# A graph layer with a table of transformed nodes: 16 more tiles go by the head, and SyncE fetches the head's last batch row by row

## The edit

The head becomes 528 tiles (66 batches), the tiles of the table 1035. GpSimd gathers 65 batches of the head; the last batch, 8 x 128 rows of x, is fetched by SyncE with one DMA for each row, DRAM to DRAM, four rows behind each store of the table and the rest behind the last store. Its indices stay in a tile of their own. Among the table's tiles SyncE's first comes after 150 of GpSimd's instead of 58. The head's indices are turned and copied before VectorE begins to centre x, and GpSimd starts when the first 64 tiles' are there. The load of x for the ending, which followed SyncE's last row in two DMAs, becomes 13 DMAs between the rows of SyncE's last two tiles. 12 of the 13 chunks of moments are taken early, and GpSimd scales four of the 13 chunks of the ending. The windows and chunk limits follow the new counts.

```diff
+HEAD, MAIN = 528, 512
 HC = 4
+X_ROWS = 4
 HB = 8
 NRING = 8
-HEAD_ENDS = (209, 296, 362, 418, 467, HEAD)
+HEAD_ENDS = (215, 304, 373, 431, 482, HEAD)
 HEAD_NODES = (5, 6, 7, 8, 9, 9)
 SUM_NODES = 256
 HALF = 32
@@ -43,18 +45,20 @@
 REL_STEP = 1
 
 
-WIN_BLOCK = 12
-WINS = (36, 40, 46, 50, 54, 60, 64, 68, 72, 76, 82)
+WIN_BLOCK = 13
+WINS = (36, 42, 48, 52, 56, 62, 66, 72, 78, 82)
 WIN = max(WINS)
 
 
-DONE, DONE_STEP = ((176, 9), (187, 11)), 5
+DONE, DONE_STEP = ((176, 9), (187, 11), (194, 12)), 5
+POOL_SCALES = (3, 6, 9, 12)
 
 
 REGS = 32
-SP_EVERY, SP_FIRST, NSP = 50, 58, 3
+SP_EVERY, SP_FIRST, NSP = 50, 150, 3
 ACT_BATCH, ACT_REST, ACT_EPI, ACT_TILES, NACT = 14, 64, 10, 9, 3
 ACT_LATE = 30
+X_WITH, X_STEP = 2, 16
...
+    IDX_FROM = (0, 64)
...
+    moments_at = [min(t + NOH + 1, NZT - 1) for t in epi_after]
+    assert epi_after == sorted(epi_after) and epi_after[-1] < NZT and len(set(moments_at)) == EPI_EARLY
...
-            return max(0, min(NHB, int((62 + 3.05 * n - 34) / (1.28 * HB))))
+            return max(0, min(NPB, int((62 + 3.05 * n - 34) / (1.28 * HB))))
...
-                e.dma_start(to[64:GB - 1, 1, :], arr[g1 + 64 * GE:(NG - 1) * GE].rearrange("(g n) -> g n", n=GE)).then_inc(s_zin, 16)
...
+            regs = [e.alloc_register(f"sp_row{k}") for k in range(REGS)]
+
+            def fetch_x(k):
+
+                i, r = divmod(k, P)
+                if r % REGS == 0:
+                    e.load(regs, xsrc_i[EX - HB + i:EX - HB + i + 1, r:r + REGS])
+                at_row = e.snap(regs[r % REGS], min_val=0, max_val=N - 1)
+                e.dma_start(hd[NHB - 1, r:r + 1, i * F:(i + 1) * F], x[bass.ds(at_row, 1), :]).then_inc(s_hx, 16)
+
+            e.wait_ge(s_hsrc, 16 * 2)
             stored = 0
             for n, (t, h) in enumerate(STORES):
                 if n == 0:
@@ -440,8 +463,20 @@
                 rows = LAST if t == NT - 1 else P
                 e.dma_start(zview[t * P:t * P + rows, h * ZT * BANK:(h + 1) * ZT * BANK],
                             zst[0:rows, n % NZS, :, :].rearrange("p k n -> p (k n)")).then_inc(s_zst[n % NZS], 16)
-            for b in range(stored, NHB):
+                for k in range(n * X_ROWS, min((n + 1) * X_ROWS, HB * P)):
+                    fetch_x(k)
+            for b in range(stored, NPB):
                 store_head(b)
+            for k in range(len(STORES) * X_ROWS, HB * P):
+                fetch_x(k)
+            def in_runs(rows, n):
+                n0, n1, run = n * EPI, min((n + 1) * EPI, N), epi_run[n]
+                return rows[n0:n1, :].rearrange("(i j) f -> i (j f)", j=run), xoflat[0:(n1 - n0) // run, n0 // P * F:(n0 // P + run) * F]
+
+            def load_x(n):
+                rows, to = in_runs(x, n)
+                e.dma_start(to, rows).then_inc(s_xre, 16)
+
             flag = fast_path_flag(e)
             with e.If(flag < 1):
                 e.wait_ge(s_me, len(METAS))
@@ -464,6 +499,9 @@
                 e.wait_ge(s_g["clr"], 16 * (len(cuts) - 1))
                 e.dma_start(xo, accd[0:NT * P, :].rearrange("(t p) f -> p t f", p=P)).then_inc(s_g["back"], 16)
                 e.wait_ge(s_sum, 1)
+                e.wait_ge(s_hx, 16 * HB * P)
+                for n in range(NEPI):
+                    load_x(n)
             with e.Else():
                 e.wait_ge(s_ez, emptied[s_ez])
                 e.wait_ge(s_wd, 16)
@@ -473,24 +511,18 @@
                     e.dma_start(hs[:, b, :, :].rearrange("p i f -> p (i f)"), hd[b, :, :]).then_inc(s_hld[b], 16)
                 table_landed(e)
                 e.wait_ge(s_met, 3)
-                regs = [e.alloc_register(f"sp_row{k}") for k in range(REGS)]
+                loaded = 0
                 for j, t in enumerate(tiles_of_queue["sp"]):
...
+                    if j == len(tiles_of_queue["sp"]) - X_WITH:
+                        e.wait_ge(s_rel, NHK)
                     for r in range(P):
                         fetch(e, regs, t, r, sp_rows[:, j % NSP, :], s_sp[j % NSP])
-                e.wait_ge(s_rel, NHK)
-
-            table_landed(e)
-            def in_runs(rows, n):
-                n0, n1, run = n * EPI, min((n + 1) * EPI, N), epi_run[n]
-                return rows[n0:n1, :].rearrange("(i j) f -> i (j f)", j=run), xoflat[0:(n1 - n0) // run, n0 // P * F:(n0 // P + run) * F]
-
-            whole, run = (NEPI - 1) * EPI, epi_run[0]
-            e.dma_start(xoflat[:, 0:whole // P * F].rearrange("p (c r) -> p c r", c=NEPI - 1),
-                        x[0:whole, :].rearrange("(c i j) f -> i c (j f)", c=NEPI - 1, j=run)).then_inc(s_xre, 16)
-            rows, to = in_runs(x, NEPI - 1)
-            e.dma_start(to, rows).then_inc(s_xre, 16)
+                        if j >= len(tiles_of_queue["sp"]) - X_WITH and r % X_STEP == X_STEP - 1 and loaded < NEPI:
+                            load_x(loaded)
+                            loaded += 1
+                assert loaded == NEPI
...
-            e.wait_ge(s_hidx, 1)
-            for t in range(HEAD):
+            for t in range(POOL_HEAD):
+                if t in IDX_FROM:
+                    e.wait_ge(s_hidx, IDX_FROM.index(t) + 1)
                 b, i = divmod(t, HB)
...
+            e.wait_ge(s_st, 9)
+            for n in POOL_SCALES:
+                y = acc[:, n * EPI:n * EPI + epi_width[n]]
+                e.tensor_scalar(y, y, bmv[:, 6:7], bmv[:, 8:9], ALU.mult, ALU.add).then_inc(s_scp, 1)
...
+                            if n + 2 == NHB - 1:
+                                e.wait_ge(s_hx, 16 * HB * P)
                             e.dma_start(hs[:, n % 2, :, :].rearrange("p i f -> p (i f)"), hd[n + 2, :, :]).then_inc(s_hld[n % 2], 16)
...
             for n, w in enumerate(epi_width):
-                y = acc[:, n * EPI:n * EPI + w]
-                e.activation(y, y, ACT.Identity, scale=bmv[:, 6:7], bias=bmv[:, 8:9]).then_inc(s_sc, 1)
+                if n not in POOL_SCALES:
+                    y = acc[:, n * EPI:n * EPI + w]
+                    e.activation(y, y, ACT.Identity, scale=bmv[:, 6:7], bias=bmv[:, 8:9]).then_inc(s_sc, 1)
...
             e.memset(wgt_f[64:GB, 1, :], 0.0).then_inc(s_pad, 1)
-            e.wait_ge(s_hsrc, 16)
-            e.tensor_copy(hsrc_f[0:HR, :], hsrc_i[0:HR, :]).then_inc(s_hcast, 1)
+            e.wait_ge(s_hsrc, 16 * 2)
+            e.tensor_copy(hsrc_f[0:HR, :], hsrc_i[0:HR, :])
+            e.tensor_copy(xhi_f[0:EX, :], xsrc_i[:, :]).then_inc(s_hcast, 1)
+
+            def take_main(to_all, r0, r1):
+                return e.tensor_copy(to_all[:, r0 * HC:r1 * HC].rearrange("p (g i) -> p i g", i=HC),
+                                     mflat[:, 0:HC * P].rearrange("p (i g) -> p i g", i=HC)[:, :, r0:r1])
 
             def take_head(to_all):
-                return e.tensor_copy(to_all[:, 0:HEAD].rearrange("p (g i) -> p i g", i=HC),
-                                     mflat[:, 0:HC * P].rearrange("p (i g) -> p i g", i=HC)[:, :, 0:HR])
+                take_main(to_all, 0, HR)
+                return e.tensor_copy(to_all[:, MAIN:HEAD], mflat[:, HC * P:HC * P + EX])
+
+
+            e.wait_ge(s_hrow, 1)
+            take_main(idx_all, 0, IDX_FROM[1] // HC).then_inc(s_hidx, 1)
+            take_main(idx_all, IDX_FROM[1] // HC, HR)
+            e.tensor_copy(idx_all[:, MAIN:HEAD], mflat[:, HC * P:HC * P + EX]).then_inc(s_hidx, 1)
 
             def centre(c):
                 t0, t1 = c * LNT, (c + 1) * LNT
@@ -808,10 +866,11 @@
                     e.tensor_tensor(xp[0:F, c, 1, 0:w], rem[0:F, n % 2, 0:w], x2l[:, 0:w], ALU.subtract).then_inc(s_xo, 1)
 
...
-                    if n[0] == 0:
-                        e.wait_ge(s_hrow, 1)
-                        take_head(idx_all).then_inc(s_hidx, 1)
...
-            e.wait_ge(s_xre, 32)
+            e.wait_ge(s_xre, 16 * NEPI)
...
+                pools = sum(k <= n for k in POOL_SCALES)
+                if n in POOL_SCALES:
+                    e.wait_ge(s_scp, pools)
+                else:
+                    e.wait_ge(s_sc, n + 1 - pools)
```

More of the change, by code:

```diff
@@ L29 @@
 LNT = 14
-HEAD = 512
+HEAD, MAIN = 528, 512
 HC = 4
+X_ROWS = 4
 HB = 8
 NRING = 8
-HEAD_ENDS = (209, 296, 362, 418, 467, HEAD)
+HEAD_ENDS = (215, 304, 373, 431, 482, HEAD)
 HEAD_NODES = (5, 6, 7, 8, 9, 9)
@@ L75, in rgcn_kernel @@
     EH = HEAD * P
-    HR = HEAD // HC
-    NHB = HEAD // HB
+    HR, EX = MAIN // HC, HEAD - MAIN
+    NHB, POOL_HEAD = HEAD // HB, HEAD - HB
+    NPB = NHB - 1
     NHK = len(HEAD_ENDS)
@@ L81, in rgcn_kernel @@
     assert NLN + 2 == F // CLS + 1 and NT % 2 == 0 and NT % LNT == 0 and CLS * F == BANK and F == 64 and R == 2 * HALF
-    assert LE < UT * P and 2 * UT * P == GE
-    assert 64 < GB <= GA <= P and HEAD % GT == 0 and HEAD % HB == 0 and HR <= P and len(WINS) * WIN_BLOCK == NGZ
+    assert LE < UT * P and 2 * UT * P == GE and GB == 65
+    assert 64 < GB <= GA <= P and HEAD % GT == 0 and HEAD % HB == 0 and HR <= P and HB <= EX and len(WINS) * WIN_BLOCK == NGZ
     NU = GT // UT
@@ L109, in rgcn_kernel @@
```

(72 more changed lines are left out.)

## The program it belongs to

```python
h = relu(layernorm(x))                          # 12500 x 64, no affine part
W = einsum('rb,bio->rio', comp, basis)          # 64 relations, 64 x 64 each
msg = h[src] * edge_weight                      # 200000 edges, dst sorted
s = segment_sum(msg, etype * N + dst)           # per relation and node
g = relu(einsum('rni,rio->no', s, W) + bias)
y = g + relu(h @ res_w.T + res_b)
out = x + (y - mean(y)) * rsqrt(var(y) + 1e-5) * gamma + beta
```

## Where the time went without the edit

| | |
|---|---|
| median of three runs | 3123.44 us (3118.09 to 3129.12) |
| the profiled execution | 3109.45 us, its span 3107.5 us |
| TensorE busy, and its weight loads | 1688.8 us (54%), 845.3 us (27%) |
| VectorE busy | 925.3 us (30%) |
| ScalarE busy | 968.6 us (31%) |
| GpSimd busy | 1469.1 us (47%) |
| granted TensorE clock, mean | 0.652 of full speed |
| DMA traffic | 308.05 MB, mean 99 GB/s |

### One profiled run, no edit

How to read it: one execution, slowest core, us unless ns; L and a number is a source line. 1 busy time by engine, 2 the same in 40 slices (tenths; PEclk the granted TensorE clock), 3 DMA queues, 4 the chain that set the end, 5 groups by cost and what they waited for, 6 DMA issues and landing times.

```text
span 3107.5 us, 36246 instructions
## 1 busy us (share of the span) xinstructions
PE 1688.8 (54%) x6504; PEld 845.3 (27%) x6553; DVE 925.3 (30%) x3200; ACT 968.6 (31%) x2171; POOL 1469.1 (47%) x1548
## 2 busy tenths in 40 slices
PE   1467787777686554464356444654575557412122
PEld 1223233222232332242223222322232223201111
DVE  1621001200000553453325333532534425112112
ACT  1455565555572532232213222312222222000001
POOL 6455455456434553453355344544454455445430
PEclk9988798888797555555565556556565565656555
DMA  6277787677683111111111111110111111001102
GB/s 119 97 283 275 267 340 290 264 286 294 245 343 118 33 38 25 32 34 25 24 26 33 24 26 21 33 26 19 31 27 22 28 23 27 16 16 18 18 13 84
DMA packets 121905, 308.05 MB, mean 99 GB/s; under 512 B 51100, under 2 KB 51319, under 8 KB 96358
## 3 DMA queue, kind: packets, MB, share of 16 engines
q1 hardware_dynamic: 59822, 236.64, 19.5%
q0 software_dynamic: 49088, 50.36, 8.7%
q10 hardware_dynamic: 12768, 18.71, 2.2%
HBM read 79.75 MB, written 225.83 MB: 98 GB/s over the span
## 4 chain that ended last, share of the span: by engine, by line
SPq 40%; issue 33%; PE 19%; another core or an unknown queue 3%; ACT 2%; DVE 2%; DMA 1%; ACTq 0%; DVEq 0%
SPq L394 28%; PE zps L1132 18%; SPq L393 8%; SPq L392 4%; ACT zst L578 1%; DMA wp<-z_table 1%; PE zps L1088 1%; DVE shared L793 0%; ACT res L650 0%; DVE shared L803 0%; PE aps L1248 0%; PE zps L1248 0%; DVE wp L798 0%; ACTq L574 0%
## 5 line engine op out<-in xcount | busy, mean ns | idle before, releaser
L555 POOL DMA_INDIRECT shared<-z_table,idx_all x1022 | 975.2, 954 | 1144.5 <-PE aps L1248 408.3
L1132 PE MATMUL zps<-wp,res 128*128 128x512 bf16 x2303 | 596.0, 413 | 191.3 <-issue 102.5
L528 POOL DMA_INDIRECT acc<-in_x,idx_all x512 | 491.7, 960 | 415.6 <-DMA head_rows<-acc 263.3
L578 ACT ACTIVATE zst<-zps 128x512 f32<-128x512 f32 (+1 forms) x784 | 449.7, 600 | 318.2 <-PE zps L1132 194.8
L700 ACT ACTIVATE res<-res,hw 128x64 f32<-128x64 f32 x512 | 176.6, 345 | 709.5 <-issue 216.6
L1132 PEld LDWEIGHTS zps<-wp,res 128*128 128x128 bf16 x2352 | 229.8, 103 | 551.0 <-issue 202.4
L1262 PE MATMUL mps<-res 128*128 128x160 f32 (+4 forms) x684 | 358.8, 629 | 20.6 <-issue 17.0
L1009 DVE TENSOR_SCALAR shared<-iota,rel_all,wgt_all 128x36 f32<-128x36 f32 (+10 forms) x1051 | 310.0, 324 | 0.4
L1248 PE MATMUL aps<-shared 128*64 128x36 f32 (+10 forms) x1030 | 178.2, 317 | 211.2 <-issue 110.6
L1248 PE MATMUL zps<-shared 128*64 128x36 f32 (+10 forms) x1014 | 173.7, 314 | 160.4 <-issue 99.4
L1001 DVE TENSOR_TENSOR zst<-zst,mps 128x160 f32 (+4 forms) x342 | 124.9, 365 | 450.8 <-PE mps L1262 302.7
(11 more groups left out here) (152 smaller groups left out, 1003.6 us busy)
## 6 DMA issues: line engine op xcount, KB each, us to landing
z_table<-zst SPq DMA_DIRECT2D x194, 1024.0 KB
wp<-z_table SPq DMA_DIRECT2D x2560, 0.2 KB
wp<-z_table ACTq DMA_DIRECT2D x1152, 0.2 KB
head_rows<-acc SPq DMA_DIRECT2D x64, 256.0 KB
shared<-z_table,idx_all POOLq DMA_INDIRECT x1022
res<-head_rows ACTq DMA_DIRECT2D x62, 256.0 KB
acc<-in_x,idx_all POOLq DMA_INDIRECT x512
zst<-in_x SPq DMA_DIRECT2D x1, 3072.0 KB
```

The lines of the kernel that those rows point to most:

```text
L528: e.indirect_dma_start(out=ring[:, b % NRING, i, :], out_offset=None, in_=x, in_offset=bass.IndirectOffsetOnAxis(ap=idx_all[:, t:t + 1], a ...
L555: e.indirect_dma_start(out=ys[:, q % NY, :], out_offset=None, in_=table[:, :], in_offset=bass.IndirectOffsetOnAxis(ap=idx_all[:, col:col + ...
L578: e.activation(to, frm, ACT.Copy).then_inc(s_ez, 1)
L1132: last = e.matmul(to, lhsT=stationary(px, pw), rhs=moving(px, pw), start=(a == 0), stop=(a == 2))
```

## Measured

The kernel now needs 5.9% more time.

The changed kernel takes 3299.72 us (median of ten runs, 3289.87 to 3318.47), the kernel before 3116.72 us beside it. The ratio is 1.059, with a 95% interval of 1.056 to 1.062: the change costs 183 us. The profiled execution's span grew from 3107.5 to 3294.6 us, by 187 us.

A forecast was written before the change was run, and what follows sets the result against it. From the table's end to the last row the prediction took SyncE's list of work to bound the kernel; -208 + 144 + 30 + 12 - 4 = -26 us gave 3097 us, range 3030 to 3210 us.

The forecast's parts named there:

- four rows just fit between two stores: In the table: four rows cost 2.0 to 3.2 us against 2.6 us of SyncE's waiting per store; +30 us for late stores.
- The prediction's own counter-case: Rows cost 0.81 us in the table too, stores fall 0.6 us behind each (+120 us): about 3237 us; slower, chance 0.37.
- The 240 rows behind the last store: After the last store, ahead of SyncE's head loads and first table row: 0.6 us for each row, +144 us.
- SyncE sets the second stage: From the end of the table to the last row, SyncE's list of work sets the time; it hardly waits.
- 104 us for each tile taken away: In SyncE's row fetches after the table: two tiles fewer at 104 us each, -208 us.
- the count of 18 in the prediction: SyncE's tiles under the new rule (first at 150 pooled tiles, then every 50, of 1035): 18 instead of 20.
- The ending: At the kernel's end: the shared scaling and one more early chunk of the ending together give -4 us.
- The loads of x in pieces: The 13 loads of x inside SyncE's last two tiles: an estimate of +12 us.
- The earlier first indices: The head's first indices made ready earlier: claimed to give nothing here.

## Review

### Why the prediction was wrong

The prediction was 3097 us (3030 to 3210), a gain of 26 us; the kernel took 3300 us and lost 183.

**The main cause.** The 1024 DMAs of one row of x each, which the change puts into SyncE's list, cost 350 us: with GpSimd gathering that batch instead, and all else as in the changed kernel, the time is 2949.35 us, 5.6% faster than the kernel before. What is paid is SyncE's time for these DMAs and their registers. SyncE's waits for ScalarE, 506 us in the table before, are down to 38 us, so its list is full. When four neighbouring rows of x left in one DMA, without any registers, the kernel took 2956.24 us. That run also had 2 packets for each row instead of 32, so it doesn't show how much of SyncE's time hangs on the packets.

**The failed step: that four rows just fit between two stores.** The prediction put 2.0 to 3.2 us for four rows (0.49 to 0.81 us each) against 2.6 us of waiting for each store, and charged 30 us for stores that leave late. The stage from the first store to the last grew by 210 us instead (801 to 1011 us), 1.07 us for each of 196 stores. Together with the 468 us of waiting that was used up, four rows took about 3.5 us, 0.87 us each. The trace has this sum in parts for the 780 rows between the first store and the last: 470 us for the DMAs (0.60 us each), 118 us for the two register instructions before each, and 95 us for 25 loads of 32 registers. The loads of registers in the changed kernel (count, ns min/median/max, first and last start in us):

```profile
L449 SPq TENSOR_LOAD <-xsrc_i x32: 698/3799/4151, 147.5 to 1360.4; - x32
```

In the kernel before, where the price was read, such a load took 2.2 us at the quiet end. And the price had been read from another DMA: the rows of the table go from DRAM to SBUF, the rows of x from DRAM to DRAM. Here the chain of waits of the changed kernel, first from 1229 us on, in the idle stage (L450 takes the register, L451 is the DMA):

```profile
1229.32 0.05 issue
1229.37 0.04 SPq L450
1229.42 0.04 issue
1229.51 0.49 SPq L451
1230.01 0.05 issue
```

and the chain of the kernel before at its quiet end, a row of the table (L393, L394):

```profile
3067.30 0.05 issue
3067.35 0.04 SPq L393
3067.40 0.04 issue
3067.46 0.03 issue
3067.49 0.23 SPq L394
```

A row of x repeats every 0.68 us, a row of the table every 0.42 us. When the rows of x were sent to SBUF instead (and stored from there in two large DMAs), the instruction took 0.23 us, the table's stage 876 us instead of 1011, and the kernel 3100.72 us, beside 3093.68 us for the kernel before. The prediction's own counter-case (a row at 0.81 us in the table, 3237 us) had the right mechanism, with a chance of 37 in 100 for slower; even it was 63 us short.

**The 240 rows behind the last store: right in kind, somewhat dearer.** Forecast +144 us, measured +166 us (232 us from the last store to the first table row, against 66). The forecast took 0.6 us for each row, and here a row repeats every 0.68 us, with 1.9 us for each load of 32 registers. That all other engines stand idle meanwhile costs little: with the head's loads ahead of these rows the kernel took 3267.62 us, 32 us less.

**SyncE sets the second stage: right. 104 us for each tile taken away: wrong.** In the kernel before with 18 tiles for SyncE instead of 20, and nothing else changed, the time fell by 117 us to 3007.43, not by 208. The tiles that stay become dearer (108.4 us against 103.6). Beside it stands that GpSimd runs ahead in the first part (196 gathers in 300 us against 145) while SyncE issues fewer rows (290 against 358); that the one causes the other is argued and not shown. From the first table row to the last the changed kernel gained 234 us, near the 208 of the forecast, only because it has 17 tiles: the count of 18 in the prediction was off by one, and that is luck. The row fetches also begin at 1007.7 us and not at 1003.5, where a load for the head stands; this changes a tile's price by 0.2 us.

**The ending: forecast -4 us, measured +38 us.** SyncE's last tile is tile 975 of 1035, while before it was tile 1039 of 1051. When its last row lands, GpSimd still has its gathers of the rest to make. The timeline of GpSimd in the changed kernel:

```profile
3231.43 0.95 POOL L588 DMA_INDIRECT shared<-z_table,idx_all  x1 [39.48 <-PE aps L1307]
3232.68 0.95 POOL L588 DMA_INDIRECT shared<-z_table,idx_all  x1 [0.30 <-issue]
```

It had stood still for 39 us with its buffers full, waiting for TensorE, which waited for SyncE's tile; then the gathers follow at 1.25 us each. In the kernel before with 18 tiles, whose last one is tile 1031 of 1051, the ending is 29 us long; in every kernel whose last tile of SyncE is 975 of 1035 it is 65 or 66 us. What the shared scaling gives isn't told apart in these numbers.

**The loads of x in pieces: +12 us forecast, none seen.** A tile of SyncE costs 108.0 us with the 13 loads in its list (GpSimd gathering the last batch) and 108.4 us without them (the kernel before with 18 tiles). The earlier first indices gave nothing that shows, as forecast: with GpSimd gathering the last batch the first store left at 140.3 us, against 140.8 us before the change (147.1 us with SyncE's rows).

The Trainium skill, DMA: Bandwidth & Descriptors, section Issuing engines are not separate DMA queues, says that starting DMAs on several engines saves only the sequencer's time to initiate them, "which is usually small relative to the DMA itself". With 256 bytes in a DMA this case is the other end: the rows cost 350 us, and between 1250 and 1350 us, where SyncE did nothing but issue them, the DMA engines were busy 2% of the time.

### What to carry to other kernels

An engine that only issues DMAs has a budget like any other: list its instructions between two fixed points, and take the price of each from the same kind of transfer, with the same destination, beside the same neighbours and with its loads of registers. What overflows the slack of a step is paid at every step and not once: 1.07 us for each of 196 stores here. Where a slow helper queue sets the time, lower its share and put nothing in its place, and keep its last piece near the end of the order.

### What the runs showed of the hardware

- A DMA of 256 bytes occupies SyncE for 0.49 us when it goes from DRAM to DRAM and for 0.23 us when it goes from DRAM to SBUF (medians of 1024 each, nearly the same list around them). The first left in 32 packets (16 of 16 bytes, 16 of 4 bytes), the second in 2 (256 and 4 bytes); which of the two differences makes the instruction longer isn't shown.
- While GpSimd issues indirect DMAs back to back, an instruction of SyncE can take 0.70 us, even one that only reads a register. The chain of the changed kernel at 1210 us, where GpSimd issues a gather every 1.25 us, against the same lines at 1229 us above:

```profile
1209.52 0.71 SPq L451
1210.23 0.69 issue
1210.92 0.70 SPq L450
1211.62 0.78 issue
1212.40 0.70 SPq L451
```

From 1184 to 1200 us GpSimd issued 14 gathers and SyncE 3 rows; from 1232 to 1248 us there was no gather and SyncE issued 22 rows. The two mostly go together in time, but beside a short run of gathers (5 between 1216 and 1232 us) SyncE still issued 21 rows; what they share isn't shown. Without the gathers the table's stage took 936 us instead of 1011, and the first store left at 82 us instead of 147.
- A load of 32 registers from SBUF took SyncE 3.8 us (median, changed kernel, L449) among the table's traffic, and 1.92 us in the idle stage.
